# A three-stage decoder layer on one core: constants first, a third place for W1, context rounding on GpSimd, and another order of the ramp

## The chip, the cores and the metric

The kernel runs on one core of a Trainium2 chip. The core has five engines, each with a queue of its own that runs strictly in order: TensorE (PE, with its weight loads PEld), VectorE (DVE), ScalarE (ACT), GpSimd (POOL) and SyncE (SP, which here only starts transfers). Waits on semaphores are written by hand, so an instruction that waits holds back all that stands behind it in its queue. The metric is the device time of one execution in microseconds, as the median of several runs. The trace is one execution taken by the hardware profiler.

## The reference

```python
x = x + gelu(layernorm(x) @ ((w1.T @ w2.T) * sparse_mask) + b2)     # attn, exact gelu
x = x + fake_quant(layernorm(x)) @ fake_quant(ctx_4096)             # xattn; q = clip(round(v/s + z), 0, 255); (q - z) * s
x = x + layernorm(x) @ weight.T + bias (+ lora where use_lora)      # ffn
# x (2, 512, 1024), ctx_4096 (2, 1024, 1024), w1, w2, weight, mask (1024, 1024), all float32
```

With these inputs the zero points are whole numbers, the mask is zero outside its band and no adapter is used, so the branches for the other cases are not taken.

## The kernel before

x is cut into eight tiles of 128 rows (`ntiles`), four for each batch. Products of float32 are made in three passes: every operand is split into a high part (`..._hi`, written by ACT with a plain copy that rounds) and a low part (`..._lo`, the rest, made by DVE or POOL), and hi·hi, hi·lo and lo·hi are added.

**The attention matrix.** For each of eight blocks s of 128 rows, `attn_block(s)` multiplies a block of W1 with a window of W2 and `attn_mask(s)` (DVE) multiplies the result with the mask into `attn_f`. W2 is transposed on PE (L479) into the banks `tb`, and `hi_parts` (ACT, L768) and `wt_lo` (DVE, L976) split it; the next transposes may use a bank only when the low part has been taken from it. W1 is split by `w1_hi` (ACT, L787) and `w1_lo` (POOL, L1319) into one of two buffers, `lnw[:, s % 2]`; so `w1_hi(s)` waits until block s - 2 is done. `attn_hi` and `attn_lo` split `attn_f`. The mask is also searched for entries outside the band (`mask_count`).

**Small constants.** ACT starts six small loads during blocks 0 to 2 (`small_loads`, L756 to L759). Five go straight to all 128 partitions by a broadcasting transfer, the sixth is b2. After `attn_mask(3)` DVE works through `constants()` (22 steps, L934 to L961), after `attn_mask(4)` through `bias_rows()`.

**The ramp.** For each tile: `mix` (attn product, L601, started by a bias row, L577), `gelu` (ACT), `x1_half` and `x1_stats` (DVE), `quantiser` (POOL, a chain of one-column operations, L1306 to L1339), `quantiser_input` (ACT) and `quantise` (DVE) to codes, `transpose_q` (L617), `xattn` (L626), `x2_tile` and `ln3_tile` (DVE), transposes of the normalised tile (L479) and `ffn` (L685). The eight tiles of `weight` are transposed and split in the same way as W2, between those steps. Each of the sixteen context tiles is scaled to 8-bit codes by ACT (`ctx_scale`, L774) and turned to bf16 in `q2` by DVE (`ctx_round`, L990); `xattn` waits for all eight of its batch. The order of all that is written out by hand in `first_steps()` of each engine, up to xattn of tile 2.

**The regular part.** From mix of tile 3 on, `step(i, b)` repeats: mix(i), ffn(i - 2), xattn(i) with the transposes between.

```python
steps(pe, first_steps, step)
```

Of the kernel before, what the change touches and what calls it, by code (L numbers as in the profile page):

```python
# [44 lines left out]
CONST_STEPS = 22  # L45
CONSTS = 15
# [4 lines left out]
def decoder_layer(nc, x, ctx_in, w1, w2, b2, mask, s1, z1, s2, z2, weight, bias, lora_a, lora_b, lora_start, out):  # L51
# [27 lines left out]
    with ExitStack() as ctx:  # L79
# [49 lines left out]
        starts = sb("starts", [P, nstart], I32)  # L129
# [16 lines left out]
        CTX_SLOTS = (2, 3, None, None, 4, 5, 6, 7)  # L146

        def ctx_at(c, p):
# [85 lines left out]
        const_done = sem("const_done")  # L234
        w1lo_done = sem("w1lo_done")
# [27 lines left out]
        def wait_alone(eng, s, value):  # L263
# [9 lines left out]
        FIRST_GROUPS = [("ln1", 0), ("ln1", 1), ("w", 0), ("w", 1), ("w", 2), ("w", 3), ("ln1", 2), ("w", 4), ("w", 5),  # L273
                        ("ln3", 0), *(("w", n) for n in range(6, ktiles))]
# [21 lines left out]
        OTHER_BANKS = {g_weight(n): fb for n in (0, 2, 4)} | {g_weight(5): xb}  # L296
# [40 lines left out]
        def _(sp):  # L337
# [13 lines left out]
            def ctx_tile(c, p):  # L351
                slot = CTX_SLOTS[c] if isinstance(c, int) and c < ktiles else None
                if slot is not None:
                    sp.wait_ge(w1lo_done, slot + 1)
                    sp.dma_start(ctx_at(c, p), cf[c]).then_inc(ctx_first[c], 16)
                elif isinstance(c, int) and c < ktiles:
                    sp.dma_start(craw[:, p, :], cf[c]).then_inc(ctx_first[c], 16)
                else:
                    sp.wait_ge(q2_done, c - 1)
                    sp.dma_start(craw[:, p, :], cf[c]).then_inc(ctx_in_s[p], 16)  # L360

            def ctx_pair(c):
                for p in range(2):
                    ctx_tile(c + p, p)
# [23 lines left out]
            for n in range(4):  # L388
                weight_tile(n)
            sp.wait_ge(attn_masked, ktiles)  # L390
            sp.dma_start(xt[:, 2, :], xf[2]).then_inc(x_in, 16)
# [22 lines left out]

            def first_steps():
                stage_dense(0)
                weight_tile(4)
                stage_dense(1)
                for n in (5, 6, 7):
                    weight_tile(n)  # L420
                ctx_pair(ktiles)
                sp.wait_ge(t32_ready, 2 * g_weight(ktiles - 4) + 2)
                sp.dma_start(bias_all, bias.partition_broadcast(P)).then_inc(bias_in, 16)
                sp.wait_ge(t32_ready, 2 * g_weight(ktiles - 3) + 2)
                sp.dma_start(b2_all, b2.partition_broadcast(P)).then_inc(b2_in, 16)
# [45 lines left out]
        def _(pe):  # L471
# [14 lines left out]
            def attn_block(s):  # L486
                p = s % 2
                pe.wait_ge(w1lo_done, s + 1)
# [32 lines left out]
            with pe.If(dense > 0):  # L521

                with pe.Fori(0, ktiles) as s:
                    pe.wait_ge(dense_in, 32 * s + 32)
                    for h in range(2):
# [5 lines left out]
                        last.then_inc(dense_mm, 1)  # L531
            with pe.Else():
# [853 lines left out]
```

## Time and profile before

| | us |
|---|---|
| median of three runs | 251.35 (250.22 to 252.86) |
| the profiled execution | 249.8 |
| its span, first to last instruction | 247.7 |
| PE busy in the span | 216.6 (87%) |
| DVE busy | 155.5 (63%) |
| ACT busy | 104.3 (42%) |
| POOL busy | 52.1 (21%) |

The span is what the views of the trace cover; the time is 2.1 us longer than the span. A share of busy time is a mean over stages that differ, so the stages are read apart: the load and transposing of the first W2 tiles, the eight attention blocks, the ramp, and the regular part.

### The profile page before, as it was taken

Reading aid. Unit: us, or ns where it says so; the run is one execution under the profiler, and the core shown is the slowest. Engines: PE = TensorE matmul, PEld = TensorE weight load, DVE = VectorE, ACT = ScalarE, POOL = GpSimd, SP = SyncE. Lnnn points to the kernel's source line nnn. Section 1 sums busy time; section 2 is a strip of 40 time slices with the busy share of each in tenths; the row PEclk is TensorE's granted clock in tenths of the full one; section 3 lists DMA queues with packets and bytes.
Section 4 is the critical chain, followed back from the end, with each engine's and each line's share of the span. In section 5 each row is a group of like instructions: output and inputs, shape, how many; then the busy total and the mean of one; then the engine's idle time right before and its main releaser. Section 6 shows DMA issues by size and latency. Waiting matters only on the chain.

```text
span 247.7 us, 3693 instructions
## 1 busy us (share of the span) xinstructions
PE 216.6 (87%) x1274; PEld 179.1 (72%) x1274; DVE 155.5 (63%) x289; ACT 104.3 (42%) x156; POOL 52.1 (21%) x107
## 2 busy tenths in 40 slices
PE   3399969669576829999999999999999999999994
PEld 2298958569464529867787698688788778868883
DVE  0546599856855984988777677477568567256211
ACT  3437433264783536383727433442342531332100
POOL 5335774630301030211012013013003001101000
PEclk9999997998797967999999999999999999999999
DMA  7999999594226570404530220220040020020031
GB/s 238 388 393 372 375 400 418 219 351 162 87 70 195 185 236 0 169 11 161 202 142 0 95 81 0 85 85 0 0 169 0 0 87 0 3 85 3 1 126 42
DMA packets 17560, 34.89 MB, mean 141 GB/s; under 512 B 1794, under 2 KB 9986, under 8 KB 17540
## 3 DMA queue, kind: packets, MB, share of 16 engines
q1 hardware_dynamic: 16816, 34.61, 38.4%
q8 instruction: 14, 0.23, 0.4%
q10 hardware_dynamic: 724, 0.01, 0.2%
q14 instruction: 6, 0.05, 0.1%
HBM read 30.42 MB, written 4.19 MB: 140 GB/s over the span
## 4 chain that ended last, share of the span: by engine, by line
PE 67%; DVE 15%; ACT 5%; POOL 4%; DMA 4%; issue 3%; SPq 1%; DVEq 0%; ACTq 0%; POOLq 0%
PE fb L685 32%; PE yb L601 10%; PE xb L626 8%; PE tb L479 7%; PE yb L494 5%; DMA raw<-in_L_attn_w 4%; DVE bn L996 3%; DVE wt_lo L976 2%; POOL lnw L1319 2%; DVE lnw L976 2%; PE xb L617 2%; DVE ln L1003 1%; DVE xt L1168 1%; PE yb L577 1%; ACT craw L774 1%
## 5 line engine op out<-in xcount | busy, mean ns | idle before, releaser
L685 PE MATMUL fb<-wt_hi,lnw 128*128 128x512 f32 x256 | 84.0, 397 | 0.0
L685 PEld LDWEIGHTS fb<-wt_hi,lnw 128*128 128x128 f32 x256 | 48.1, 188 | 9.6
L685 PE MATMUL fb<-wt_lo,lnw 128*128 128x512 f32 x128 | 49.9, 390 | 0.0
L1306 POOL TENSOR_TENSOR veps<-mv,powc 128x1 f32<-128x1 f32 x24 | 4.6, 190 | 145.2 <-DVE mv L999 145.0
L601 PE MATMUL yb<-attn_hi,lnw 128*128 128x200 f32 (+2 forms) x160 | 33.5, 303 | 0.0
L996 DVE BATCH_NORM_STATS2 bn<-xt 128x6 f32<-128x512 f32 (+1 forms) x48 | 30.8, 683 | 2.6 <-issue 0.7
L494 PE MATMUL yb<-wt_hi,lnw 128*128 128x272 f32 (+1 forms) x128 | 28.0, 310 | 3.4 <-POOL lnw L1319 3.4
L626 PE MATMUL xb<-q,q1t 128*128 128x512 bf16 x128 | 30.0, 380 | 1.1 <-ACT q1t L841 1.1
L768 ACT ACTIVATE lnw<-tb 128x512 fp32r<-128x512 f32 x32 | 17.4, 592 | 28.6 <-PE tb L479 28.6
L601 PEld LDWEIGHTS yb<-attn_hi,lnw 128*128 128x128 f32 x160 | 28.3, 211 | 0.6
L976 DVE TENSOR_TENSOR lnw<-tb,lnw 128x512 fp32r<-128x512 f32 x32 | 20.5, 680 | 13.0 <-ACT lnw L768 13.0
L479 PE MATMUL tb<-ident,raw 128*128 128x128 f32 x96 | 16.8, 333 | 13.1 <-DVE wt_lo L976 4.9
L685 PEld LDWEIGHTS fb<-wt_lo,lnw 128*128 128x128 f32 x128 | 24.1, 188 | 4.4
L1191 DVE TENSOR_TENSOR xt<-fb,xt 128x512 f32<-128x512 f32 (+1 forms) x16 | 11.0, 689 | 23.7 <-PE fb L685 23.7
L494 PEld LDWEIGHTS yb<-wt_hi,lnw 128*128 128x128 f32 x128 | 22.6, 209 | 4.3 <-POOL lnw L1319 4.2
L768 ACT ACTIVATE wt_hi<-tb 128x512 fp32r<-128x512 f32 x24 | 13.5, 598 | 26.4 <-PE tb L479 26.4
L479 PEld LDWEIGHTS tb<-ident,raw 128*128 128x128 f32 x96 | 14.0, 172 | 14.6 <-issue 5.3
L601 PE MATMUL yb<-attn_lo,lnw 128*128 128x200 f32 (+2 forms) x80 | 23.9, 299 | 0.0
L976 DVE TENSOR_TENSOR wt_lo<-tb,wt_hi 128x512 fp32r<-128x512 f32 x24 | 15.6, 680 | 12.8 <-ACT wt_hi L768 12.8
L1003 DVE TENSOR_SCALAR ln<-xt,mv,rstd 128x1024 f32<-128x1024 f32 (+1 forms) x16 | 15.0, 936 | 13.2 <-POOL rstd L1308 11.1
L626 PEld LDWEIGHTS xb<-q,q1t 128*128 128x128 bf16 x128 | 12.0, 98 | 14.9 <-ACT q1t L841 3.0
L1319 POOL TENSOR_TENSOR lnw<-q,lnw 128x1024 fp32r<-128x1024 f32 x8 | 19.0, 2372 | 9.9 <-ACT lnw L787 9.8
(92 smaller groups left out, 285.4 us busy)
## 6 DMA issues: line engine op xcount, KB each, us to landing
craw<-in_ctx SPq DMA_DIRECT2D x10, 512.0 KB, 5.0
raw<-in_L_attn_w SPq DMA_DIRECT2D x8, 512.0 KB, 9.5
q<-in_L_attn_w SPq DMA_DIRECT2D x8, 512.0 KB, 8.7
xt<-in_x SPq DMA_DIRECT2D x8, 512.0 KB, 5.0
raw<-in_L_ffn_weight SPq DMA_DIRECT2D x8, 512.0 KB, 4.5
out<-xt SPq DMA_DIRECT2D x7, 512.0 KB, 2.6
q<-in_ctx SPq DMA_DIRECT2D x6, 512.0 KB, 8.7
fbuf<-in_L_attn_sparse_mask SPq DMA_DIRECT2D x4, 512.0 KB, 8.4
```

The source lines that it names most:

```text
L479: last = pe.transpose(banks(g)[h][:, k * P:(k + 1) * P], src[:, (h * kh + k) * P:(h * kh + k + 1) * P], ident[:, :])
L494: last = pe.matmul(yb[p][:, 0:w], lnw[:, p, a, k, :], wt[b][:, k, w0:w0 + w], start=(k == 0 and n == 0), stop=(k == ktiles - 1 and n == 2))
L601: last = pe.matmul(yb[h][:, a - h * half:b - h * half], ln1t[:, l, s, :], attn[r][:, s, a - w0:b - w0], start=False, stop=(final and m == ...
L617: last = pe.transpose(tq[:, k * P:(k + 1) * P], qb[:, k * P:(k + 1) * P], ident_b[:, :])
L626: return pe.matmul(xb[h][:, :], q1t[:, k, :], q2[:, b * ktiles + k, h * half:(h + 1) * half], start=(k == 0), stop=(k == ktiles - 1), skip ...
L685: last = pe.matmul(fb[h][:, :], ln3_buffer(i)[:, l, k, :], wt[r][:, k, cols], start=False, stop=(k == ktiles - 1 and m == 2), skip_group_c ...
L768: act.activation(dst(h), banks(g)[h][:, :].rearrange("p (k c) -> p k c", c=P), ACT.Copy).then_inc(hi_done, 1)
L976: dve.tensor_tensor(dst(h), banks(g)[h][:, :].rearrange("p (k c) -> p k c", c=P), src_hi(h).bitcast(F32), ALU.subtract).then_inc(lo_done, 1)
L996: dve.bn_stats(bn[:, n, 6 * h:6 * h + 6], xt[:, i % XR, h * half:(h + 1) * half]).then_inc(bn_done[n], 1)
L1003: return dve.tensor_scalar(dst, xt[:, i % XR, :], mv[:, n, 0:1], rstd[:, n:n + 1], ALU.subtract, ALU.mult)
L1191: dve.tensor_tensor(xt[:, t % XR, cols], fb[h][:, :], xt[:, t % XR, cols], ALU.add).then_inc(out_done, 1)
L1319: pool.tensor_tensor(lnw[:, p, 1, :, :], w1_all[:, s, :, :], lnw[:, p, 0, :, :].bitcast(F32), ALU.subtract).then_inc(w1lo_done, 1)
```

## The change

Six things change.

1. ACT starts the six small loads as its first instructions. Five of them go to one partition only (`row`, `row_i`). DVE begins with `constants()`, now 25 steps: it turns the four adapter starts to float32, waits for a product on PE that spreads the row over all partitions (ones in `xa[0:1]` times `row`), copies the result from the bank and goes on as before. PE makes that product ahead of its first transposes. `bias_rows()` follows after the low parts of two W2 tiles.
2. W1 has a third place, in parts of `attn` that are filled late: `W1_BUFFER = (0, 1, 2, 1, 0, 1, 0, 1)`; only block 2 uses it. ACT does `w1_hi(s + 1)` ahead of the W2 split, POOL does `w1_lo(s + 1)` ahead of `attn_lo(s - 1)`, and SP loads W1 and W2 ahead of the mask blocks.
3. Tile 0 of x is normalised earlier and transposed on PE ahead of attention block 7, and the count of mask entries (`outside_windows`) is put inside block 7. DVE splits tile 0 ahead of `attn_mask(7)`.
4. `ctx_round` goes from DVE to POOL (all sixteen). xattn of tile 0 waits for the context tiles one by one (`arriving`).
5. In the ramp `first_steps()` is another order on every engine. PE now does mix(0), mix(1), mix(2), then xattn(0), xattn(1), and only then ffn(0); before, xattn(0) came ahead of mix(2) and ffn(0) ahead of xattn(1). More weight and LN groups use the banks `fb` and `xb` (`FB_GROUPS`, `XB_GROUPS`).
6. SP's order of loads follows: one weight tile, three context tiles and x tile 1 after the masks; x tile 2 and the other weight and context tiles mixed after the flags. `bias_load` waits for the transposes of weight tile 4 and holds what stands behind it in SP's queue.

`step(i, b)` keeps its order of work, but for the last two context tiles, which POOL rounds.

```diff
-        CTX_SLOTS = (2, 3, None, None, 4, 5, 6, 7)
+        CTX_SLOTS = (2, 3, 4, 5, 6, 7, None, None)
+        W1_BUFFER = (0, 1, 2, 1, 0, 1, 0, 1)
...
-                wait(act, attn_ready, s - 1)
-                act.activation(lnw[:, s % 2, 0, :, :], w1_all[:, s, :, :], ACT.Copy).then_inc(w1hi_done, 1)
+                before = [t for t in range(s) if W1_BUFFER[t] == W1_BUFFER[s]]
+                if before:
+                    act.wait_ge(attn_ready, before[-1] + 1)
+                act.activation(w1_split(s)[0], w1_all[:, s, :, :], ACT.Copy).then_inc(w1hi_done, 1)
...
+            for n, v in enumerate((s1, s2, z1, z2)):
+                act.dma_start(row[:, n:n + 1], v.partition_broadcast(1)).then_inc(small_in, 16)
+            act.dma_start(row_i[:, :], lora_start.partition_broadcast(1)).then_inc(small_in, 16)
+            act.dma_start(ln3[0:2, 0:half], b2.rearrange("(a d) -> a d", a=2)).then_inc(small_in, 16)
...
             pe.wait_ge(const_done, IDENTITIES)
+            pe.wait_ge(const_done, IDENTITIES + 1)
+            pe.wait_ge(cst_step, 1)
+            pe.matmul(xb[0][:, 0:4 + nstart], xa[0:1, :], row[:, :], start=True, stop=True).then_inc(row_spread, 1)
...
                 dve.wait_ge(small_in, SMALL_LOADS)
+                cstep(dve.tensor_copy(row[:, 4:4 + nstart], row_i[:, :]))
+                dve.wait_ge(row_spread, 1)
+                cstep(dve.tensor_copy(ld4[:, :], xb[0][:, 0:4]))
+                cstep(dve.tensor_copy(starts[:, :], xb[0][:, 4:4 + nstart]))
...
-                if s == ktiles - 1:
-                    outside_windows()
-                attn_block(s)
+                if s < ktiles - 1:
+                    attn_block(s)
             transposes(ln1[:, :], G_LN1_0, ln1_done, 1)
+            attn_block(ktiles - 1, outside_windows)
...
+                if arriving:
                     for k in range(ktiles - 1):
+                        pe.wait_ge(q2_done, k + 1)
+                        for h in range(2):
+                            product(k, h)
+                    pe.wait_ge(q2_done, ktiles)
...
+            def ctx_round(c):
+                pool.wait_ge(ctxv_done, c + 1)
+                pool.tensor_scalar(q2[:, c, :], codes(c), ZI[:, 1:2], None, ALU.subtract).then_inc(q2_done, 1)
...
             def first_steps():
+                rsqrt_of(0, 1)
+                rsqrt_of(0, 2)
+                ctx_round(0)
```

PE's new list in `first_steps()`: weight tile 0, mix(0), tile 1 of x, weight 1, 2, mix(1), tile 2, weight 3, mix(2), transpose_q(0), weight 4, xattn(0), weight 5, transpose_q(1), weight 6, xattn(1), ln3 of tile 0, open_fb, weight 7, ffn(0) first half with tile 3 of x in its middle, ffn(0) second half with transpose_q(2), xattn(2) with ln3 of tile 1.

The first place is DVE at the start of the program (`wt_lo` is the low part of W2, `qb,nnz` the count of mask entries, `attn_f` the masked block). Before:

```order
L976 TENSOR_TENSOR wt_lo<-tb,wt_hi 128x4x128 x4
L1030 TENSOR_SCALAR qb,nnz<-fbuf 128x824
L976 TENSOR_TENSOR wt_lo<-tb,wt_hi 128x4x128 x2
L1030 TENSOR_SCALAR q1t,nnz<-fbuf 128x56
L1030 TENSOR_SCALAR q1t,nnz<-fbuf 128x696
L1050 TENSOR_TENSOR attn_f<-yb,fbuf 128x200
```

Now (`row`, `ld` and `starts` are the constants on their way, `cst` what is made of them):

```order
L993 CAST row<-row_i 1x4
L995 COPY ld<-xb 128x4
L996 COPY starts<-xb 128x4
L998 RECIPROCAL cst<-ld 128x2
L999 TENSOR_SCALAR cst<-ld 128x2
L1000 TENSOR_TENSOR cst<-ld 128x1
L1002 TENSOR_SCALAR cst<-cst 128x1
```

These and eighteen more small instructions now stand ahead of the first low part of W2; before they stood between blocks 3 and 4.

The second place is POOL after the attention blocks (`veps` and `rstd` are the two steps of a reciprocal root, `qs` the quantiser's three columns, `q2` the context in bf16). Before:

```order
L1306 TENSOR_TENSOR veps<-mv,powc 128x1
L1308 TENSOR_TENSOR rstd<-veps,powc 128x1
L1336 TENSOR_TENSOR qs<-rstd,cst 128x1
L1337 TENSOR_TENSOR qs<-rstd,cst 128x1
L1339 TENSOR_SCALAR qs<-mv,qs,ld4 128x1
```

Now:

```order
L1385 TENSOR_SCALAR q2<-q2,cst 128x1024 x3
L1367 TENSOR_TENSOR veps<-mv,powc 128x1
L1369 TENSOR_TENSOR rstd<-veps,powc 128x1
L1402 TENSOR_TENSOR qs<-rstd,cst 128x1
L1403 TENSOR_TENSOR qs<-rstd,cst 128x1
L1405 TENSOR_SCALAR qs<-mv,qs,ld4 128x1
```

Three context tiles of 1024 columns now run ahead of the first quantiser; four more and the second quantiser stand ahead of the eighth context tile.

The third place is DVE in the ramp, between the split of x tile 1 and the next products (`lnw` is the split of a normalised tile, `xt` is `x1_half`, `ln1` the normalised tile). Before:

```order
L1133 TENSOR_TENSOR xt<-xt,fbuf 128x512
L996 BN_STATS bn<-xt 128x6 x2
L999 BN_AGGR mv<-bn 128x2
L976 TENSOR_TENSOR lnw<-tb,lnw 128x512 x2
L990 TENSOR_SCALAR q<-craw,cst 128x1024
L990 TENSOR_SCALAR q<-q,cst 128x1024
L976 TENSOR_TENSOR wt_lo<-fb,wt_hi 128x4x128 x2
L1149 TENSOR_SCALAR qb<-fbuf,cst 128x1024
```

Now:

```order
L1039 TENSOR_TENSOR lnw<-fb,lnw 128x512 x2
L1196 TENSOR_TENSOR xt<-xt,fbuf 128x512
L1068 TENSOR_SCALAR ln<-xt,mv,rstd 128x1024
L1061 BN_STATS bn<-xt 128x6 x2
L1064 BN_AGGR mv<-bn 128x2
L1039 TENSOR_TENSOR wt_lo<-xb,wt_hi 128x4x128 x2
L1039 TENSOR_TENSOR wt_lo<-tb,wt_hi 128x4x128 x2
L1039 TENSOR_TENSOR lnw<-xb,lnw 128x512 x2
```

The context is gone from DVE, and the normalised tile 2 and two weight tiles now stand between the split of tile 1 and that of tile 2.

## Rows read from the trace of the kernel before

**Rows 1.** Stretches: us, busy (instructions) by engine, granted PE clock, DMA share, GB/s.

```profile
13.80:54.88 41.08, 33.59 (x245) 32.15 (x243) 30.55 (x84) 18.90 (x31) 23.96 (x19) 0.96 0.96 359
54.88:75.00 20.12, 14.92 (x96) 14.17 (x96) 13.68 (x22) 13.10 (x17) 2.26 (x5) 0.83 0.36 126
120.85:247.70 126.85, 123.51 (x688) 98.34 (x686) 72.70 (x120) 41.41 (x64) 14.38 (x45) 1.00 0.14 55
```

**Rows 2.** Timeline of PE, attention blocks: start, us, instruction, idle before and its releaser.

```profile
13.80 0.52 PE L494 MATMUL yb<-wt_hi,lnw 128*128 128x200 f32 x1
...
37.51 1.76 PE L479 MATMUL tb<-ident,raw 128*128 128x128 f32 x8 [2.01 <-DVE wt_lo L976]
...
49.02 0.36 PE L494 MATMUL yb<-wt_hi,lnw 128*128 128x200 f32 x1 [1.93 <-POOL lnw L1319]
...
51.78 1.03 PE L479 MATMUL tb<-ident,ln 128*128 128x128 f32 x8
54.88 0.79 PE L577 MATMUL yb<-brow,pick 128*128 128x512 f32 x1 [2.06 <-DVE lnw L976]
```

**Rows 3.** Loads: the last small one (ACT's queue), and landing times of the W2 tiles.

```profile
23.60 0.56 ACTq L759 DMA_DIRECT2D ln<-in_L_attn_b  x1
DMA to landing us min/median/max: 3.4/9.5/10.2
```

**Rows 4.** Timeline of DVE: the constants, and the first normalised tile.

```profile
31.27 0.15 DVE L934 RECIPROCAL cst<-ld 128x2 f32<-128x2 f32 x1
...
34.68 1.49 DVE L955 TENSOR_SCALAR lsel<-lsel 128x2 f32<-128x2 f32 x1
...
36.69 1.27 DVE L976 TENSOR_TENSOR wt_lo<-tb,wt_hi 128x512 fp32r<-128x512 f32 x2
...
46.69 2.82 DVE L1003 TENSOR_SCALAR ln<-xt,mv,rstd 128x1024 f32<-128x1024 f32 x1 [1.01 <-POOL rstd L1308]
```

**Rows 5.** Timeline of DVE after the attention blocks.

```profile
56.74 0.81 DVE L1003 TENSOR_SCALAR ln<-xt,mv,rstd 128x1024 f32<-128x1024 f32 x1 [2.18 <-issue]
...
61.30 0.69 DVE L1133 TENSOR_TENSOR xt<-xt,fbuf 128x512 f32<-128x512 f32 x1 [0.17 <-ACT fbuf L815]
62.09 1.28 DVE L996 BATCH_NORM_STATS2 bn<-xt 128x6 f32<-128x512 f32 x2
...
63.60 1.23 DVE L976 TENSOR_TENSOR lnw<-tb,lnw 128x512 fp32r<-128x512 f32 x2
64.75 0.74 DVE L990 TENSOR_SCALAR q<-craw,cst 128x1024 bf16<-128x1024 uint8 x1
```

**Rows 6.** Timeline of POOL: two splits of W1, a quantiser operation, and a whole quantiser.

```profile
33.78 2.37 POOL L1319 TENSOR_TENSOR lnw<-q,lnw 128x1024 fp32r<-128x1024 f32 x1 [0.16 <-ACT lnw L787]
...
46.62 2.34 POOL L1319 TENSOR_TENSOR lnw<-q,lnw 128x1024 fp32r<-128x1024 f32 x1
...
64.80 0.74 POOL L1337 TENSOR_TENSOR qs<-rstd,cst 128x1 f32<-128x1 f32 x1
...
89.97 0.19 POOL L1306 TENSOR_TENSOR veps<-mv,powc 128x1 f32<-128x1 f32 x1 [2.56 <-DVE mv L999]
...
91.01 0.19 POOL L1337 TENSOR_TENSOR qs<-rstd,cst 128x1 f32<-128x1 f32 x1
91.38 0.34 POOL L1339 TENSOR_SCALAR qs<-mv,qs,ld 128x1 f32<-128x1 f32 x1 [0.18 <-POOL qs L1337]
```

**Rows 7.** POOL, groups by line: an operation that only writes.

```profile
L1279 POOL MEMSET brow<- 128x512 f32 x1 | 0.5, 524 | 0.0
```

**Rows 8.** The chain of waits in the regular part: start, us, what.

```profile
139.88 1.94 PE xb L626 x9
...
145.31 8.22 PE fb L685 x36
153.54 0.87 PE tb L479 x8
155.79 0.46 PE xb L617 x8
```

More of the change, by code:

```diff
@@ L128, in decoder_layer @@
         nnz_d = sb("nnz_d", [P, 1], F32)
-        starts = sb("starts", [P, nstart], I32)
+        starts = sb("starts", [P, nstart], F32)
+        row = sb("row", [1, 4 + nstart], F32)
+        row_i = sb("row_i", [1, nstart], I32)
         lsel = sb("lsel", [P, 16], F32)
@@ L386, in weight_tile @@
                 sp.dma_start(raw[:, n % 4, :], wv[n]).then_inc(raw_in[n % 4], 16)
[L388 to L391, printed above, removed]
+            weight_tile(0)
+            ctx_tile(0)
+            x1_load()
+            ctx_tile(1)
+            ctx_tile(2)
             sp.wait_ge(flags_ready, 1)
@@ L623, in xattn @@
                 wait(pe, x2_done, 2 * i)
-                pe.wait_ge(q2_done, ktiles * (b + 1))
+                arriving = isinstance(i, int) and i == 0
+                if not arriving:
+                    pe.wait_ge(q2_done, ktiles * (b + 1))
                 def product(k, h):
@@ L627, in product @@
                                      start=(k == 0), stop=(k == ktiles - 1), skip_group_check=True)
[L628 removed]
+                if arriving:
                     for k in range(ktiles - 1):
[L630 to L632 removed]
+                        pe.wait_ge(q2_done, k + 1)
+                        for h in range(2):
+                            product(k, h)
+                    pe.wait_ge(q2_done, ktiles)
+                else:
+                    for h in range(2):
+                        for k in range(ktiles - 1):
+                            product(k, h)
+                        if h == 0 and between:
+                            between()
                 with pe.If(shifted > 0):
@@ L689, in ffn, with weight_transposes @@
                     last.then_inc(ffn_done, 1)
-            def weight_transposes(first, end):
-                for n in range(first, end):
-                    if n == 5:
-                        pe.wait_ge(x2_done, 2)
-                    transposes(raw[:, n % 4, :], g_weight(n), raw_in[n % 4], 16 * (n // 4) + 48)
+            def weight_transposes(n):
+                transposes(raw[:, n % 4, :], g_weight(n), raw_in[n % 4], 16 * (n // 4) + 48)
             def ln1_transposes(i):
@@ L828, in gelu_tile @@
                 if below(i, ntiles - 1):
-                    seed_yb(i + 1)
+                    for h in range(2):
+                        seed_yb(i + 1, h)
             def quantiser_input(i):
@@ L847, in ln3_hi @@
                 hi_parts(lambda h: ln3_buffer(i)[:, 0, h * kh:(h + 1) * kh, :], g_ln3(i))
-            def seed_fb(i):
-                for h in range(2):
-                    if isinstance(i, int) and i == 0:
-                        act.wait_ge(fb_open, h + 1)
-                        act.wait_ge(bias_in, 16)
-                    else:
-                        act.wait_ge(out_done, 2 * i + h + 1)
-                    act.activation(fb[h][:, :], bias_all[:, h * half:(h + 1) * half], ACT.Copy).then_inc(fb_seeded, 1)
@@ L859, in weight_hi, with seed_fb @@
-            def weight_hi(first, end):
-                for n in range(first, end):
-                    hi_parts(wt_hi(n), g_weight(n))
+            def seed_fb(i, h):
+                if isinstance(i, int) and i == 0:
+                    act.wait_ge(fb_open, h + 1)
+                    act.wait_ge(bias_in, 16)
+                else:
+                    act.wait_ge(out_done, 2 * i + h + 1)
+                act.activation(fb[h][:, :], bias_all[:, h * half:(h + 1) * half], ACT.Copy).then_inc(fb_seeded, 1)
@@ L906, in step @@
                 if last_ctx:
-                    ctx_pair(2 * ktiles - 2)
+                    for c in range(2 * ktiles - 2, 2 * ktiles):
+                        ctx_scale(c)
                 if below(i, ntiles - 1):
@@ L913, in step @@
                     ln3_hi(i - 1)
-                    seed_fb(i - 1)
+                    for h in range(2):
+                        seed_fb(i - 1, h)
             steps(act, first_steps, step)
@@ L1356, in step @@
                         rsqrt_of(0, i + 1)
+                if b == 0:
+                    for c in range(2 * ktiles - 2, 2 * ktiles):
+                        ctx_round(c)
                 if below(i, ntiles):
```

446 lines of the change are left out of this document (244 added, 202 removed).

## The prediction

> **What bounds the kernel now.** I read the stretches first [rows 1]. From the start of mix(3), at 120.85 us, to the end PE works 123.5 of 126.85 us at the full clock (2.4 GHz): that part is PE's, and `step` keeps its work, so I carry it over as 126.85 us. What can move is the 120.85 us ahead of it. There PE waits. In the attention stretch from 13.80 to 54.88 it works 33.6 of 41.1 us. In the first 20 us of the ramp it works 14.9 us, and at a mean granted clock of 0.83, so part of the time at 1.2 GHz. The timeline of PE tells what ended the long waits in the attention stretch [rows 2]: 2.01 us for a DVE low part, after which PE needed 1.76 us for eight transposes that take 0.87 us in the regular part [rows 8]; 1.93 us for POOL's split of W1; 2.06 us for DVE's split of tile 0. The rest of the 7.5 idle us are waits of about half a us.
>
> **Part 1, the start.** DVE's constants now stand ahead of the first W2 tile's low part, and PE may not use the bank again without it. Six loads are issued by ACT from about 0.7 us on; at 0.56 us each at most [rows 3] the last leaves at about 3.5. When it lands the trace doesn't show: a 512 KB transfer needs 3.4 us at best and 9.5 in a full queue [rows 3], so a small one is there between 4 and 13 us. The last small load of before left at 23.6 and its group was used at 31.27 [rows 3, 4] without a wait, which bounds it at 7.1 us after issue. I take 6 us, since a few bytes in another queue are nearest to the 3.4. Then one cast, the row product and two copies, 0.9 us by small operations of 0.15 [rows 4], and the 22 old steps. These took 5.4 us (31.27 to 36.69), but 1.49 of it was one two-column operation that ended with a POOL split [rows 4, 6], and POOL has nothing to split yet; I take 3.5. So DVE is free at about 10.4, one W2 tile's round of transposes, split and second tile follows, and block 0 starts near 14.8 instead of 13.80: 1.0 us lost. The bounds are 0.5 us gained and 6 lost.
>
> **Part 2, the attention blocks.** From block 0 to mix(0) the old trace has 33.6 us of work [rows 1]. The constants no longer stand between blocks 3 and 4 (2.01 us, and some 1.2 us of slow clock behind it). `w1_lo` no longer queues behind `attn_lo` and the reciprocal root (1.93). Tile 0's transposes ahead of block 7 let ACT and DVE split it while PE does block 7, so the 2.06 us go as well. What comes in: weight tile 0's transposes, 0.87 us, and PE's reading of flags and its branches, which the 2.06 us had hidden and DVE's own show as 2.18 [rows 5]; I put 0.8 on PE. So 33.6 - 1.2 + 0.9 + 0.8 = 34.1 us, and mix(0) starts at 14.8 + 34.1 = 48.9 instead of 54.88: **6.0 us gained**. The third place adds slack for block 2 alone: blocks 3, 5, 6 and 7 still wait for the block two before. It costs nothing while ACT's split and POOL's 2.37 us [rows 6] fit under a block and eight transposes, some 3.9 us.
>
> **Part 3, the ramp.** Eight context roundings stood on DVE between mix(0) and mix(2) before, at 0.74 us each [rows 5]. Now DVE's queue is the chain. From `attn_mask(7)`, 1.8 us ahead of mix(0), to the split of tile 2 it holds: flags and branches 2.2; five splits of two halves at 1.23; three sets of statistics at 1.6 (1.28, the aggregate, the gaps); two halves of x1 at 0.69; two normalisations at 0.8 [rows 5]; one wait of 0.85 for a reciprocal root. That is 17.0 us. Then POOL's part. The two-column operation of 34.68 ended at 36.17, as the W1 split that ran since 33.78 ended at 36.15; the normalisation at 46.69 took 2.82 us instead of 0.81, with a split on POOL until 48.96; and POOL's 0.19 us operation took 0.74 beside a context rounding on DVE [rows 4 to 6]. So some DVE operations and POOL's keep each other out. With POOL's roundings in a row, two operations here (x1 half 1, normalisation of tile 2) may wait up to a whole rounding. The rows show it for `tensor_scalar`, not for the sum of two tensors, so each wait lies between 0 and one rounding; I take 1.1 each, by the 1.49 row. mix(2) starts at 48.9 - 1.8 + 17.0 + 2.2 = 66.3.
>
> The price of a rounding on POOL is not in the trace. An operation that only writes takes 0.52 us for 512 columns [rows 7], so 1.0 for 1024; one that reads two tensors 2.37 [rows 6]. This one reads one: I take 1.5.
>
> Then DVE does x1 of tile 1, `quantise(0)`, a weight split and the statistics, 5.0 us, with three more such waits, 3.3: 74.6. The second quantiser on POOL, 1.75 us (89.97 to 91.72) [rows 6], is ahead of the eighth context tile, 1.5; PE's last two products of xattn(0), 0.45, end at 78.3. PE's own way (mix(2), transpose_q, weight 4, 14 products) is shorter by some 3 us. From there it is PE: 6 sets of transposes at 0.87, 2 of 0.46, 32 products of xattn at 0.215, 48 of ffn(0) at 0.228 [rows 8], open_fb 0.45: 24.4 us, and 1.6 us for hand-overs between engines. Mix(3) starts at 104.3 instead of 120.85: **16.55 us gained**, of which 10.55 in the ramp. mix(2) now stands where PE waited for the context and the weights, and xattn(1) ahead of ffn(0), so the waits at 0.83 of the clock [rows 1] get fewer; I count no gain for the clock beyond that.
>
> The Trainium skill (SBUF — State Buffer, section SBUF: two separate sides) says that the port pair of VectorE and GpSimd is an exclusive lock for the whole instruction, which a VectorE operation with two SBUF inputs takes too. The three pairs above agree for one-input operations; by the page all five waits stand as taken, by the rows' own kind only two, and the sum would be 3.3 us better.
>
> **The sum.** The profiled execution took 249.8 us, 1.55 below the median of 251.35. 249.8 - 16.55 = 233.25 for it; against the median, 251.35 - 16.55 = 234.8. I say 234.5.
>
> **Rivals.** *Context is cheap on GpSimd.* Roundings at 1.0 us and no waits on DVE take 5 x 1.1 + 0.5 off the chain; PE's own way ends 3 us earlier and bounds it, with smaller waits after: about 6 us off, 228.5. For it: the 1.0 us row, and that a wait needs an overlap. Against: the three pairs of rows. The skill (GPSIMD Engine Reference, section Engine selection) puts GpSimd at roughly line rate for one input, which would be this case.
>
> *Late constants, or a queue that stands.* Small loads at 11 us put all of part 1 and 2 back by 5 us; a rounding at 2.37 us adds 8 x 0.87 to POOL's chain, of which 4 come through. Either gives 239 to 240, both 244. For it: every engine's queue is in order, and `bias_load` on SP and two context scalings on ACT now stand ahead of needed work. Against: the transfers of the ramp use 0.36 of the DMA time [rows 1].
>
> *GpSimd becomes the bound, slower.* POOL needs 8 roundings and two quantisers from about 56 us (mix(0) + 7) to the end of xattn(0). At 4.0 us a rounding, 56 + 32 + 3.5 + 3 + 0.45 = 95 us, which eats all of the 16.55: from there the kernel is slower, and at twice the dearest row, 4.7 us, it ends near 257. For it: no row has 8-bit input on POOL. Against: no POOL row costs more than 2.4 ns a column.
>
> *The constants don't leave the path*: the 5.4 us only move to the start. That is in the second rival; its price is there 5.
>
> **Chances.** Forecast (230.5 to 238.5) 0.5; cheap context (226 to 230.5) 0.2; late constants or a standing queue (238.5 to 249) 0.24; slower 0.06. The range 227.5 to 243 leaves out about 0.05 below and 0.13 above. A measurement of this kernel can tell about 1% from no change. Faster by over 1%, below 248.8: 0.92. Within: 0.03. Slower: 0.05.
>
> **What would show it.** Block 0 starts at 14 to 16 us; there is no wait of 2 us between blocks; mix(0) starts near 49, xattn(0) ends near 78, mix(3) starts near 104 and takes 126.9 us from there. POOL's rounding shows 1.0 to 2.4 us, and normalisations beside it take over 1.5 instead of 0.8. I am wrong if small loads land after 10 us, if a rounding costs over 3 us, or if the part from mix(3) grows.

## The result and the profile after

The changed kernel took 243.61 us (median of four runs, 243.0 to 244.67) beside 252.11 for the kernel before on the same chip (250.22 to 253.89): ratio 0.967, 95% interval 0.959 to 0.975. It is faster, by 8.5 us where 16.55 were forecast, and 0.6 us above the upper end of the range. The profiled execution took 243.0 us, its span is 241.0. Some executions of the kernel before, and of e7 below, took 1.5% and more longer at a lower granted clock; the medians below leave them out.

First the stretches (start and end, length, busy time and instructions of each engine, granted clock, DMA share, GB/s). They are block 0 to mix(0), mix(0) to the end of xattn(0), from there to mix(3), and mix(3) to the end; the first and last answer to [rows 1]. A stretch begins where its first product starts on the timeline, as in [rows 1]; the chain of work puts block 0 0.35 us later, at 16.39, which the expectations of the experiments use.

```profile
16.04:49.84 33.80, 31.17 (x253) 30.54 (x251) 24.29 (x57) 16.73 (x30) 23.42 (x17) 1.00 0.82 310
49.84:86.36 36.52, 23.68 (x172) 19.16 (x171) 22.02 (x38) 22.24 (x30) 28.59 (x24) 0.95 0.64 233
86.36:113.83 27.47, 26.46 (x146) 19.19 (x146) 20.68 (x33) 18.95 (x27) 17.19 (x14) 0.95 0.39 128
113.83:241.00 127.17, 123.72 (x688) 98.15 (x686) 71.28 (x117) 41.67 (x64) 22.93 (x48) 1.00 0.15 56
```

The last stretch kept its 127 us. The loss sits in the second: PE works 23.7 of 36.5 us there, and POOL is the busiest engine. The timeline of PE, with what ended each wait (answers to [rows 2]):

```profile
7.36 0.56 PE L553 MATMUL xb<-row,xa 1*128 1x8 f32 x2 [7.36 <-DVE row L993]
11.86 1.94 PE L522 MATMUL tb<-ident,raw 128*128 128x128 f32 x8 [2.05 <-DVE wt_lo L1039]
...
16.04 0.52 PE L540 MATMUL yb<-wt_hi,lnw 128*128 128x200 f32 x1
...
40.90 0.36 PE L540 MATMUL yb<-wt_hi,lnw 128*128 128x272 f32 x1 [1.59 <-issue]
43.98 1.04 PE L522 MATMUL tb<-ident,ln 128*128 128x128 f32 x8
...
49.02 1.06 PE L522 MATMUL tb<-ident,raw 128*128 128x128 f32 x8 [1.04 <-issue]
...
66.14 0.50 PE L627 MATMUL yb<-brow,pick 128*128 128x512 f32 x1 [1.23 <-DVE lnw L1039]
...
74.40 2.33 PE L678 MATMUL xb<-q,q1t 128*128 128x512 bf16 x10 [0.89 <-ACT q1t L891]
77.58 0.60 PE L678 MATMUL xb<-q,q1t 128*128 128x512 bf16 x2 [0.85 <-POOL q L1385]
80.40 0.60 PE L678 MATMUL xb<-q,q1t 128*128 128x512 bf16 x2 [2.21 <-POOL q L1385]
85.33 1.03 PE L678 MATMUL xb<-q,q1t 128*128 128x512 bf16 x2 [4.32 <-POOL q L1385]
```

The waits of 2.01, 1.93 and 2.06 us in the attention blocks are gone; one of 1.59 has come in ahead of block 6 and one of 1.04 ahead of weight tile 0. Tile 0's transposes (43.98) stand ahead of block 7 and wait for nothing. mix(2) starts at 66.14. Then PE waits three times, 7.4 us in all, for POOL's roundings. POOL's chain in the stretch, as the chain of work that ended last shows it, and the roundings by tile (shortest, median and longest in ns, first and last start; answers to [rows 6]):

```profile
58.30 8.90 POOL q L1385 x3
68.93 11.41 POOL q L1385 x4
82.07 2.96 POOL q L1385
```

```profile
L1385 POOL TENSOR_SCALAR q<-q,cst x6: 2833/2838/3265, 58.3 to 74.7; 128x1024 bf16<-128x1024 uint8 x6
L1385 POOL TENSOR_SCALAR q<-craw,cst x10: 2836/2850/2986, 77.5 to 129.8; 128x1024 bf16<-128x1024 uint8 x10
```

From 58.30 to 85.03 POOL does eight roundings (23.3 us) and two quantisers without a gap. A rounding takes 2.83 us or more, where 1.5 was put and 1.0 to 2.4 was expected. Last, DVE (answers to [rows 4, 5]), the ACT instruction that one of its rows waited for, and the POOL instructions beside two of them:

```profile
7.05 0.16 DVE L993 CAST row<-row_i 1x4 f32<-1x4 int32 x1 [7.05 <-DMA ln<-in_L_attn_b]
11.04 1.27 DVE L1039 TENSOR_TENSOR wt_lo<-tb,wt_hi 128x512 fp32r<-128x512 f32 x2
...
36.72 2.88 DVE L1068 TENSOR_SCALAR ln<-xt,mv,rstd 128x1024 f32<-128x1024 f32 x1 [0.78 <-POOL rstd L1369]
39.52 1.27 DVE L1039 TENSOR_TENSOR wt_lo<-tb,wt_hi 128x512 fp32r<-128x512 f32 x2
...
58.48 1.46 DVE L1196 TENSOR_TENSOR xt<-xt,fbuf 128x512 f32<-128x512 f32 x1
59.87 0.80 DVE L1068 TENSOR_SCALAR ln<-xt,mv,rstd 128x1024 f32<-128x1024 f32 x1
...
70.25 0.75 DVE L1212 TENSOR_SCALAR qb<-fbuf,cst 128x1024 bf16<-128x1024 uint8 x1 [3.93 <-ACT fbuf L885]
...
108.80 1.54 DVE L1068 TENSOR_SCALAR ln<-xt,mv,rstd 128x1024 f32<-128x1024 f32 x1 [1.80 <-POOL rstd L1369]
```

```profile
68.97 1.24 ACT L885 ACTIVATE fbuf<-xt,qs 128x1024 uint8<-128x1024 f32 x1 [4.24 <-POOL qs L1405]
```

```profile
36.66 2.39 POOL L1379 TENSOR_TENSOR lnw<-q,lnw 128x1024 fp32r<-128x1024 f32 x1
...
108.68 2.85 POOL L1385 TENSOR_SCALAR q<-craw,cst 128x1024 bf16<-128x1024 uint8 x1
```

The constants take 4.0 us from the landing at 7.03. The wait ahead of block 6 is DVE's: the normalisation of tile 0 takes 2.88 us beside a W1 subtraction on POOL, and the low part of W2 tile 7, which block 6 needs, stands behind it. POOL's roundings hold up more than PE: the first quantiser stands behind three of them, ACT waits 4.24 us for it, and DVE's `quantise(0)` 3.93 us for ACT.

### The profile page after: what moved, and what is told of

Its sections match the earlier page's. It is cut to its first block, busy times and chain, and to the rows that moved or that the text cites. A ratio compares the mean times of both kernels' runs of the same rounds, so it can differ in the third digit from the quotient of the medians.

```text
span 241.0 us, 3701 instructions
## 1 busy us (share of the span) xinstructions
PE 211.0 (88%) x1276; PEld 172.2 (71%) x1276; DVE 144.5 (60%) x276; ACT 104.9 (44%) x156; POOL 98.0 (41%) x124
## 4 chain that ended last, share of the span: by engine, by line
PE 63%; POOL 16%; DVE 9%; issue 4%; DMA 3%; ACT 2%; DVEq 1%; ACTq 1%; POOLq 0%
PE fb L744 29%; POOL q L1385 12%; PE yb L540 10%; PE tb L522 8%; PE xb L678 8%; PE yb L651 6%; DVE bn L1061 3%; POOL rstd L1369 2%; DMA ln<-in_L_attn_b 2%; DMA craw<-in_ctx 1%; PE xb L666 1%; DVE wt_lo L1039 1%; DVE ln L1068 1%; DVE xt L1196 1%; POOL veps L1367 1%
## 5 line engine op out<-in xcount | busy, mean ns | idle before, releaser
L1385 POOL TENSOR_SCALAR q<-craw,cst 128x1024 bf16<-128x1024 uint8 x10 | 28.7, 2874 | 5.8 <-ACT craw L828 5.8
L651 PE MATMUL yb<-attn_hi,lnw 128*128 128x200 f32 (+2 forms) x160 | 30.5, 284 | 0.0
L822 ACT ACTIVATE lnw<-tb 128x512 fp32r<-128x512 f32 x28 | 15.2, 593 | 26.1 <-PE tb L522 26.1
L1039 DVE TENSOR_TENSOR lnw<-tb,lnw 128x512 fp32r<-128x512 f32 x28 | 18.1, 684 | 13.8 <-ACT lnw L822 13.8
L651 PEld LDWEIGHTS yb<-attn_hi,lnw 128*128 128x128 f32 x160 | 25.5, 190 | 0.6
L885 ACT ACTIVATE fbuf<-xt,qs 128x1024 uint8<-128x1024 f32 (+1 forms) x8 | 9.9, 1242 | 35.7 <-POOL qs L1405 35.7
L1260 DVE TENSOR_TENSOR xt<-fb,xt 128x512 f32<-128x512 f32 (+1 forms) x16 | 10.9, 687 | 23.7 <-PE fb L744 23.7
L1068 DVE TENSOR_SCALAR ln<-xt,mv,rstd 128x1024 f32<-128x1024 f32 (+1 forms) x16 | 16.5, 1031 | 13.5 <-POOL rstd L1369 13.5
L540 PE MATMUL yb<-wt_hi,lnw 128*128 128x272 f32 (+1 forms) x112 | 23.1, 296 | 1.6 <-issue 1.6
L1379 POOL TENSOR_TENSOR lnw<-q,lnw 128x1024 fp32r<-128x1024 f32 x7 | 16.8, 2394 | 14.6 <-ACT lnw L839 14.6
L540 PEld LDWEIGHTS yb<-wt_hi,lnw 128*128 128x128 f32 x112 | 18.6, 195 | 2.0 <-issue 1.8
```

Of the source, the lines that this page charges most:

```text
L540: last = pe.matmul(yb[p][:, 0:w], hi_lo[a][:, k, :], wt[b][:, k, w0:w0 + w], start=(k == 0 and n == 0), stop=(k == ktiles - 1 and n == 2))
L651: last = pe.matmul(yb[h][:, a - h * half:b - h * half], ln1t[:, l, s, :], attn[r][:, s, a - w0:b - w0], start=False, stop=(final and m == ...
L822: act.activation(dst(h), banks(g)[h][:, :].rearrange("p (k c) -> p k c", c=P), ACT.Copy).then_inc(hi_done, 1)
L1039: dve.tensor_tensor(dst(h), banks(g)[h][:, :].rearrange("p (k c) -> p k c", c=P), src_hi(h).bitcast(F32), ALU.subtract).then_inc(lo_done, 1)
L1068: return dve.tensor_scalar(dst, xt[:, i % XR, :], mv[:, n, 0:1], rstd[:, n:n + 1], ALU.subtract, ALU.mult)
L1260: dve.tensor_tensor(xt[:, t % XR, cols], fb[h][:, :], xt[:, t % XR, cols], ALU.add).then_inc(out_done, 1)
```

## Experiments

**Theory:** the failed step is the price of a rounding on POOL; eight of them ahead of xattn(0) set its end. **Rivals:** the order (POOL's list, or the new order of the ramp, is late whoever rounds); DVE would be as late with the roundings; the gain is held back at the start or in the attention blocks. All times are medians of four or five runs, of e7 of seven, to compare with 243.61; e6 is one run. The kernel before, run with each of three sets, had medians of 251.56 (e1 to e4), 250.73 (e5 to e8) and 250.06 (e9 to e12), where it had 252.11 beside the changed kernel; so differences of up to 2 us between sets decide nothing without a row.

### The roundings

**e1: roundings on DVE.**

```diff
-                pool.tensor_scalar(q2[:, c, :], codes(c), ZI[:, 1:2], None, ALU.subtract).then_inc(q2_done, 1)
+                dve.tensor_scalar(q2[:, c, :], codes(c), ZI[:, 1:2], None, ALU.subtract).then_inc(q2_done, 1)
```

The roundings stand between DVE's other work, and two steps of DVE moved by one place: the statistics of tile 1 ahead of the low part of weight tile 3, and the low part of weight tile 4 ahead of the statistics of tile 3.

> The changed kernel with the sixteen context roundings issued on DVE (0.75 us each) instead of POOL; nothing else moved. Theory (the price of a rounding on POOL, 2.9 us, is what fails): the products of tile 0's attention over the context no longer wait for POOL, its end falls from 86.0 us to 77 to 79, mix(3) starts at 104 to 106 instead of 114.0, time 234 to 237 us. Rival A (the place in the order is what is late, whichever engine rounds): the end stays at 84 or later and the time at 241 to 245. Rival B (DVE becomes the bound, since 8 x 0.75 = 6 us come to the 28.6 us that it is busy of 36.5): less than half of the gain, 238 to 241.

234.46 us (233.49 to 234.87), ratio to before 0.931 [0.921, 0.942]. The roundings of the first six tiles and PE at tile 0's attention:

```profile
L1061 DVE TENSOR_SCALAR q<-q,cst x6: 744/750/751, 55.2 to 75.3; 128x1024 bf16<-128x1024 uint8 x6
```

```profile
74.96 1.16 PE L522 MATMUL fb<-ident,raw 128*128 128x128 f32 x8 [1.61 <-DVE wt_lo L1039]
76.17 3.40 PE L678 MATMUL xb<-q,q1t 128*128 128x512 bf16 x15
79.41 1.04 PE L522 MATMUL tb<-ident,raw 128*128 128x128 f32 x8
```

The products run without a wait and end at 79.6 (77 to 79 was expected), though mix(2) started 2.5 us later than in the trace of after (68.65). Moving the roundings to another engine gave 9.15 us. Both rivals fall (e2 below keeps DVE's list as it is, so the two moved steps are not the cause), but DVE, now back to back from 67 us on, costs PE 1.61 us ahead of weight tile 4.

**e2: the same order, cheaper roundings on POOL.** Half of each context tile is left out.

```diff
-                pool.tensor_scalar(q2[:, c, :], codes(c), ZI[:, 1:2], None, ALU.subtract).then_inc(q2_done, 1)
+                pool.tensor_scalar(q2[:, c, 0:half], codes(c)[:, 0:half], ZI[:, 1:2], None, ALU.subtract).then_inc(q2_done, 1)
```

> The changed kernel with POOL rounding only the first 512 of the 1024 columns of each context tile (the second products read the first half again, so half of the context is left out); order and waits as in the changed kernel. It gives a rounding about the 1.5 us that the prediction counted. Theory (price): tile 0's attention over the context ends at 78 to 80 us, time 235 to 238 us. Rival (order, not price): the end stays above 83 and the time at 241 to 244.

231.75 us (231.0 to 232.38), below the 235 to 238 expected. A rounding took 1.63 us in the mean:

```profile
L1385 POOL TENSOR_SCALAR q<-q,cst 128x512 bf16<-128x512 uint8 x6 | 9.7, 1634 | 1.2 <-ACT q L828 1.2
```

```profile
74.20 3.42 PE L678 MATMUL xb<-q,q1t 128*128 128x512 bf16 x15 [0.46 <-ACT q1t L891]
77.45 1.04 PE L522 MATMUL tb<-ident,raw 128*128 128x128 f32 x8
```

xattn(0) ends at 77.6 and the span is 230.3, where the prediction's steps give 247.7 - 16.55 = 231.15. Order, waits and engines are those of the change; only the price is the predicted one. With it the forecast holds to 0.9 us of the span, in part by luck. mix(2) came at 68.15 instead of 66.3, and the five waits of DVE that the sum holds came to 0.7 us instead of 5.5. PE waits last for ACT's copy (0.46 us) here, and POOL's eighth rounding was done at 76.7: PE's own way, which the sum put 3 us ahead, sets the end.

**e6: the price by itself.** Six extra instructions on POOL before its first work:

```diff
+            probe(probe_b, probe_8, powc[:, 0:1])
+            probe(probe_b, probe_8, 1.0)
+            probe(probe_b, probe_h, powc[:, 0:1])
+            probe(probe_b, probe_f, powc[:, 0:1])
+            probe(craw[:, 1, :], probe_f, powc[:, 0:1])
+            probe(probe_b[:, 0:half], probe_8[:, 0:half], powc[:, 0:1])
```

> The changed kernel with six more POOL instructions ahead of its first W1 subtraction, on a buffer not yet in use, each 128x1024 but the last: uint8 to bf16 less a column of scalars (the rounding as it is), the same less a constant, bf16 to bf16, f32 to bf16 and f32 to f32 less a column, and the first with 512 columns. Theory (POOL takes some 2.8 us for this instruction whatever else stands beside it, and the columns set it): the first 2.75 to 2.95 us, the half 1.4 to 1.7 us. Rival A (the rounding is dear only beside a busy DVE): the first 1.0 to 1.6 us. Rival B (the uint8 source or the column of scalars is what is dear): bf16 to bf16, or the constant, under 1.8 us. The kernel starts its blocks some 5 us later.

One run, 253.23 us, with (busy us, mean ns):

```profile
L1395 POOL TENSOR_SCALAR craw<-craw,powc 128x1024 f32<-128x1024 f32 x1 | 3.1, 3088 | 0.1
L1395 POOL TENSOR_SCALAR craw<-craw,powc 128x1024 bf16<-128x1024 uint8 x1 | 2.8, 2844 | 0.1
L1395 POOL TENSOR_SCALAR craw<-craw,powc 128x1024 bf16<-128x1024 f32 x1 | 2.8, 2842 | 0.1
L1395 POOL TENSOR_SCALAR craw<-craw,powc 128x1024 bf16<-128x1024 bf16 x1 | 2.8, 2837 | 0.1
L1395 POOL TENSOR_SCALAR craw<-craw 128x1024 bf16<-128x1024 uint8 x1 | 2.8, 2800 | 0.1
L1395 POOL TENSOR_SCALAR craw<-craw,powc 128x512 bf16<-128x512 uint8 x1 | 1.6, 1562 | 0.1
L1398 POOL MEMSET craw<- 128x1024 f32 x1 | 1.0, 951 | 0.1
```

The price is the instruction's own: 2.84 us beside a DVE that had only a few small operations to do, where the trace of after has 2.83 to 2.99 but for one of 3.27. Source type and a constant in place of the column change 0.04 us. 512 columns less save 1.28 us: by this estimate 2.5 ns a column and some 0.28 us besides. The memset of as many columns took 0.95 us.

**e7: roundings on POOL in the kernel before**, nothing else changed (the same edit as e1, the other way, with the roundings put between POOL's quantisers).

```diff
-                dve.tensor_scalar(q2[:, bass.ds(c, 1), :], codes(c, p).rearrange("p (o n) -> p o n", o=1), ZI[:, 1:2],
-                                  None, ALU.subtract).then_inc(q2_done, 1)
+                pool.tensor_scalar(q2[:, c, :], codes(c, c % 2), ZI[:, 1:2], None, ALU.subtract).then_inc(q2_done, 1)
```

> The kernel before with its sixteen roundings on POOL and nothing else of the change. Theory (2.9 us a rounding on POOL, eight ahead of tile 0's attention over the context, which began at about 80 us): POOL's eight end after 80, the attention of tile 0 a few us later than before, while DVE has 6 us less to do in the ramp; 250 to 258 us, so no gain. Rival (taking 6 us from DVE is what the change gains): 244 to 248.

253.08 us beside 250.73, ratio 1.010 [1.006, 1.015]: slower by 1%. xattn(0) waits for POOL there, where [rows 5] had DVE at 0.74 us each:

```profile
80.65 5.89 PE L626 MATMUL xb<-q,q1t 128*128 128x512 bf16 x16 [3.56 <-POOL q L1311]
```

Its products also take 5.89 us at a granted clock of 0.61, where the kernel before takes 3.63 at 1.00. This part alone loses 2.4 us in the old order. In the new order, which brings xattn(0) sooner, it costs 9.15 (e1).

**e8: POOL's order alone.**

```diff
-                rsqrt_of(0, 1)
-                rsqrt_of(0, 2)
                 ctx_round(0)
+                rsqrt_of(0, 1)
                 ctx_round(1)
+                rsqrt_of(0, 2)
                 ctx_round(2)
-                quantiser(0)
                 ctx_round(3)
+                quantiser(0)
...
-                quantiser(1)
                 ctx_round(7)
+                quantiser(1)
...
-                ctx_round(11)
                 rsqrt_of(2, 1)
+                ctx_round(11)
```

> The changed kernel with POOL's list alone reordered: context tiles 0 and 1 are rounded ahead of the reciprocal roots of tiles 1 and 2, tile 3 ahead of the quantiser of tile 0, tile 7 ahead of the quantiser of tile 1. Theory (the price is the cause, and the order can only use the 6 us in which POOL stood idle): POOL starts on the context at 52 instead of 58.3 us, its eight roundings end at 79 to 81 instead of 85.0, and the reciprocal roots put behind them cost the mixes about 1 us; time 239 to 241.5. Rival A (order is all of it): 235 to 237. Rival B (what the mixes lose eats the gain): 243 to 245.

241.1 us (240.95 to 242.19). The last pair of products of xattn(0) still waits:

```profile
82.30 1.03 PE L678 MATMUL xb<-q,q1t 128*128 128x512 bf16 x2 [2.47 <-POOL q L1385]
```

They end at 83.3 instead of 86.4, in a run whose mix(0) came 1.3 us later. Order alone gives 2.5 us, beside the 9.15 of e1.

### The start and the attention blocks

**e3: tile 0 normalised behind W2 tile 7.**

```diff
                 if s < ktiles - 2:
                     wt_lo(s + 2, G_W2 + s + 2)
+                if s == 5:
+                    ln1_normalised(0)
...
-                if s == 4:
-                    ln1_normalised(0)
```

> The changed kernel with DVE's normalise of tile 0 behind the low half of W2 tile 7 instead of ahead of it, so that block 6 no longer waits for an instruction that stood 2.88 us beside a W1 subtraction on POOL. Theory: the 1.59 us before block 6 go, all later work comes that much sooner, time 241.5 to 242.5 us. Rival (POOL's chain of roundings sets the end of tile 0's attention whatever comes ahead of it, or the loads do): 243 to 244.

241.99 us, 1.6 less. That is the size of the 1.59 us wait: PE now waits nowhere between block 0 and block 7, and xattn(0) ends at 84.8 instead of 86.4.

**e11: e1 and e3 together.**

```diff
+                dve.tensor_scalar(q2[:, c, :], codes(c), ZI[:, 1:2], None, ALU.subtract).then_inc(q2_done, 1)
...
+                if s == 5:
+                    ln1_normalised(0)
```

> All roundings on DVE (as e1_dve_round) and the normalise of tile 0 behind the low half of W2 tile 7 (as e3_norm_later). Theory (the two costs are independent: 9.1 and 1.6 us): 232.3 to 233.5. Rival (the context loads or DVE's chain set the time from 67 us on, so the earlier start is lost): 234 to 235.

232.3 us (231.75 to 232.4), 11.3 less, where e1 and e3 saved 9.15 and 1.62 singly, 10.8 together. As far as times of different sets tell, the two are independent.

**e4: W2 tile 0 ahead of the constants.**

```diff
+            transposes(raw[:, 0, :], G_W2, raw_in[0], 16)
             pe.matmul(xb[0][:, 0:4 + nstart], xa[0:1, :], row[:, :], start=True, stop=True).then_inc(row_spread, 1)
...
+            wt_lo(0, G_W2)
             constants()
-            for n in range(2):
-                wt_lo(n, G_W2 + n)
+            wt_lo(1, G_W2 + 1)
```

> The changed kernel with the transposes of W2 tile 0 ahead of the row product on PE, and its low half ahead of the constants on DVE. Theory (the late start of 2.6 us is the row product and the constants in front of W2 tiles 0 and 1): the first transpose starts at 4.2 us instead of 7.84, block 0 at 14.0 to 14.5 instead of 16.4, time 241 to 242 us. Rival (the loads set the pace of the attention blocks, so an earlier start only waits later): block 7 ends where it did, time 243 to 244.

242.78 us, 0.8 less, which the sets don't tell from nothing. The first transposes start at 4.33, but the third set hardly sooner than the 14.45 of after, and block 0 at 15.37 instead of 16.04:

```profile
13.78 1.94 PE L522 MATMUL tb<-ident,raw 128*128 128x128 f32 x8 [3.49 <-DVE wt_lo L1039]
```

```profile
8.78 1.59 DVE L999 TENSOR_SCALAR cst<-ld 128x2 f32<-128x2 f32 x1
```

Neither forecast is what happened: the constants moved behind one low part and in front of the next, now beside POOL's first W1 subtraction, and one of them took 1.59 us as in [rows 4]. So the start is bound by the constants on DVE (4.0 us, here 5.4), ahead of whichever tile comes second.

**e9: without the third place for W1.**

```diff
-        W1_BUFFER = (0, 1, 2, 1, 0, 1, 0, 1)
+        W1_BUFFER = (0, 1, 0, 1, 0, 1, 0, 1)
```

> The changed kernel with the third place for W1 taken away: block 2 uses the place of block 0 again, ScalarE's list otherwise as it is. Theory (ScalarE splits W1 block 2 at 17.87 us, ahead of the end of block 0 at 19.5; without the place it must wait for that end, and POOL's 2.4 us and the high halves of W2 tile 3 behind it come some 2 us later): a wait of 1 to 3 us before block 1 or 2, time 244 to 246. Rival (the place hides nothing that is late): within 0.5 us of 243.6.

243.68 us, as the rival had it. ScalarE does wait, but PE doesn't; the transposes ahead of blocks 1 and 2 start at 21.07 and 24.96, with no wait between:

```profile
21.34 1.06 ACT L839 ACTIVATE lnw<-q 128x1024 fp32r<-128x1024 f32 x1 [3.28 <-PE yb L540]
```

**e12: tile 0's transposes behind block 7.**

```diff
-            transposes(ln1[:, :], G_LN1_0, ln1_done, 1)
             attn_block(ktiles - 1, outside_windows)
+            transposes(ln1[:, :], G_LN1_0, ln1_done, 1)
```

> The changed kernel with the transposes of tile 0 behind the last attention block again, as in the kernel before. Theory (placed ahead of it, their copies and low halves lie beside the block's 3 us, and only the products are left on the path): they and the waits for their halves, 2 to 3 us, come back before mix(0), time 245 to 247. Rival (POOL's roundings, which are late anyway, hide it): 243.5 to 244.5.

244.94 us (244.19 to 245.18), between the two forecasts, nearer to the theory's. PE now waits ahead of weight tile 0 for 2.63 us instead of 1.04:

```profile
51.40 1.06 PE L522 MATMUL tb<-ident,raw 128*128 128x128 f32 x8 [2.63 <-DVE lnw L1039]
```

So this part is worth some 1.3 to 1.6 us.

### The better version

**e5: roundings shared.** On e3, with context tiles 0 and 4 to 7 on DVE, whose list is reordered around them, and eleven on POOL.

```diff
+        ON_DVE = (0, 4, 5, 6, 7)
```

> The changed kernel with the roundings of context tiles 0 and 4 to 7 on DVE and of the other eleven on POOL, with the normalise of tile 0 behind the low half of W2 tile 7, and with the statistics of tile 3 moved behind the low half of weight tile 6. Theory (POOL's price times the number of roundings in front of tile 0's attention over the context sets its end; the wait before block 6 adds to it): POOL does three roundings there, about 9 us, DVE five, under 4 us; that attention ends at 75.5 to 77.5 us, time 229.5 to 232 us. Rival (the DVE chain, back to back from 67 us on when all roundings were on it, stays the bound): 233 to 235.

235.99 us (235.71 to 236.44): the expectation missed. xattn(0) ended at 76.4 as forecast, and then ffn(0) stood:

```profile
94.65 0.76 PE L753 MATMUL fb<-wt_hi,lnw 128*128 128x512 f32 x1 [2.49 <-ACT fb L915]
```

```profile
90.80 1.24 ACT L837 ACTIVATE craw<-craw,ld,cst 128x1024 uint8<-128x1024 f32 x1 [4.37 <-DMA craw<-in_ctx]
```

Context tile 10 is loaded into the place of tile 8, and ScalarE's queue, with the seeding of `fb`, stood behind that load. POOL freed the place late, at 87.7: ScalarE had the codes of tiles 8 and 9 ready by 82.1, but POOL first stood for the statistics of tile 3, which this run's DVE list does later:

```profile
84.01 0.19 POOL L1386 TENSOR_TENSOR veps<-mv,powc 128x1 f32<-128x1 f32 x1 [3.75 <-DVE mv L1078]
84.81 5.67 POOL L1404 TENSOR_SCALAR q<-craw,cst 128x1024 bf16<-128x1024 uint8 x2
```

So the new order and POOL's 2.84 us made this wait together; no run takes them apart.

**e10: tiles 1 to 3 on POOL, the other thirteen on DVE.**

```diff
-        ON_DVE = (0, 4, 5, 6, 7)
+        ON_DVE = (0, *range(4, 2 * ktiles))
```

> As e5_split, but POOL rounds context tiles 1 to 3 alone and DVE the other thirteen. Theory (what e5_split lost, 2.5 us before the second FFN half of tile 0 and the slower products behind it, was the load of context tile 10 waiting for POOL to free its place): ScalarE does not wait for that load, tile 0's attention over the context ends at 76 to 77 us as there, time 231.5 to 233.5. Rival (DVE, back to back again, is what sets the rest): 234 to 236.

231.92 us (231.66 to 232.5), ratio to before 0.929 [0.924, 0.935]: it beats both kernels, as e11 does (0.929 [0.924, 0.935]); the two are not told apart. The wait of e5 is gone. That the plain e11 does as well says that three roundings fewer on DVE were worth little.

## Why the prediction was wrong

*The start* (block 0 at 14.8). The small loads landed at 7.03 instead of 6, the constants took 4.0 us where the two terms make 4.4, and from there to block 0 it took 5.0 us instead of 4.4. Block 0 started at 16.04: 1.24 us late, inside the bounds given.

*The attention blocks* (34.1 us, mix(0) at 48.9). 33.80 us, mix(0) at 49.84; the waits of [rows 2] went as described. That the sum came out is luck: PE's work was 31.17 us where 33.6 - 1.2 + 0.9 = 33.3 was put, and its waits 2.63 where 0.8 was. Of these 1.59 is a new wait that the prediction did not name, though [rows 4] held its price, 2.82 us for a normalisation beside a W1 subtraction (e3). Gain 5.04 us instead of 6.0. The third place, to which the prediction gave slack only, is worth nothing that can be measured (e9).

*DVE's chain* (mix(2) at 66.3). 66.14: the sum held, in part by luck, as mix(0) was 0.94 late and the two waits came to 0.77 us instead of 2.2. The next step, the statistics of tile 1 at 74.6, came at 74.3 for another reason: not three waits of 1.1 us, of which none came, but the 3.93 us for the first quantiser.

*The failed step: "I take 1.5" for a rounding, with 2.37 as the dearest.* It measured 2.84 us beside a nearly idle DVE (e6) and 2.83 to 3.27 in place. The bounds were wrong, not only the value between them: an operation that reads two tensors was taken as dearer than one that reads one, and no row showed that. Here the one-input operation is the dearer, 2.84 against 2.39 us. Nor does "no POOL row costs more than 2.4 ns a column" hold in the trace of before: a subtraction of 272 columns took 0.79 us (32.83), 2.9 ns a column. With the price the path was wrong: the sum lets the second quantiser start at 74.6, when DVE is ready, and counts one rounding behind it, but POOL was still at its roundings until 80.3, and all eight and both quantisers were on the path. So xattn(0) ended at 86.4 instead of 78.3. The rival "GpSimd becomes the bound" had the right mechanism and sum: 56 us and eight roundings, plus 3.5 + 3 + 0.45, give 85.7 at 2.84. It got 0.06 as it was asked to price a loss, at 4.0 us a rounding. The rival of 239 to 240 let only 4 of 7 us through; of the 10.7 that 2.84 adds to the 1.5, 8.1 came through.

The Trainium skill (GPSIMD Engine Reference, section Engine selection) puts GpSimd at roughly line rate for one input. The trace does not agree: 2.84 us on POOL and 0.75 on DVE for the same instruction.

*Five waits of 1.1 us between DVE and POOL.* They came smaller and fewer, 0.77 us instead of 5.5. The one that came is the x1 half at 58.48, 1.46 us instead of 0.69. Beside a rounding, a normalisation that began 0.12 us after it took 1.54 instead of 0.80, and one that began later none of it (59.87). Beside a W1 subtraction one was held for all of it (36.72).

The Trainium skill (SBUF — State Buffer, section SBUF: two separate sides) states an exclusive lock for the whole instruction. The row at 36.72 agrees with that; the row at 108.80 does not, since that normalisation ended at 110.34 while the rounding ran until 111.53.

*From xattn(0) to mix(3)* (26.0 us). 27.47 in after, with PE at a granted clock of 0.95 in the mean, and of 0.50 (1.2 GHz) in the 1.92 us that eight transposes take right after the long wait; in e2, where that wait is absent:

```profile
77.62:103.46 25.84, 24.68 (x145) 17.81 (x145) 20.44 (x34) 18.82 (x28) 12.14 (x15) 1.00 0.55 194
```

*The rest* (126.85): 127.17.

Together: 0.94 late at mix(0), regained on DVE's chain; 8.1 at xattn(0); 1.5 to mix(3); 0.3 after it: the span is 9.85 us above the 231.15 of the steps. e2, which changes only the price, takes the span to 230.3.

## What to carry to other kernels

An instruction's price on another engine is not bounded by a row of another kind there, even one that looks heavier: where a sum hangs on eight of them in a row, the range must go up to where that engine becomes the bound. Work moved off a busy engine lands in another queue with buffers and waits of its own; count that queue from its first to its last instruction ahead of the consumer. Once the order brings the consumer sooner, slow work that was hidden stands on the path (2.4 us in the old order, 9.15 in the new).

## What the runs showed of the hardware

GpSimd takes 2.80 to 2.84 us for 128x1024 less a scalar into bf16, whatever the source type, 3.09 into float32, 2.39 for the difference of two float32 tensors and 0.95 for a memset. A DVE instruction that began 0.12 to 0.18 us after such a one-input operation took 0.74 to 0.77 us longer (108.80 and 58.48 in after), one that began 1.6 us after it took its usual 0.80 us (59.87); one beside the two-input operation was held for the full length of that (36.72). In e10, with DVE busy beside them, POOL's three roundings took 3.30 us in the mean.

The 200-column products of block 0 take up to 0.41 us at first and 0.27 later. The step came at 17.6 us in after, at 19.2 in e5 and at 20.9 in e9, where PE's instructions are the same up to there; the granted clock is shown as 1.00 throughout. As far as these runs tell it is a difference of a run, not of a kernel. It moves what follows: the transposes ahead of block 1 start at 19.52 in after and at 21.07 in e9.
